# Eight looked-up tables in every half of the batch, and a stationary operand of 122 columns for the dot products

## The diff under test

Tables 21 and 25 join the six others: all eight are looked up in all eight halves, eighteen are gathered in all of them, and the separate path of the extra tables goes. In `gram` the stationary operand is columns 1 to 122 of a group rather than all 128: it leaves out the dense slot in front and the zeros behind, so `dots` has 122 rows, and the transposes of `back` have 122 columns.

```diff
+PACKED = (SPG - 1) * ROWS + TABLES
-HOT = [6, 8, 10, 11, 17, 19]
-EXTRA = [25, 21]
-MORE = 4
-GATHERED = [t for t in range(TABLES) if t not in HOT + EXTRA] + EXTRA[::-1]
+HOT = [6, 8, 10, 11, 17, 19, 21, 25]
+GATHERED = [t for t in range(TABLES) if t not in HOT]
...
             for t in range(2):
-                gather(None, t, GATHERED[:NG - NE])
-            with pool.Fori(1, MORE) as k:
+                gather(None, t)
+            with pool.Fori(1, NHALF) as k:
                 for t in range(2):
-                    gather(k, t, GATHERED[:NG - 1])
-            with pool.Fori(MORE, NHALF) as k:
-                for t in range(2):
-                    gather(k, t, GATHERED)
+                    gather(k, t)
...
                     for m in range(4):
                         group = embT[:, t, 4 * b + m, :, :]
-                        out = dots_ps[b % 2][:, m * 128:(m + 1) * 128].rearrange("p (s c) -> p s c", s=SPG)
-                        mm = nc.tensor.matmul(out[:, :, 0:COLS], group.rearrange("d s r -> d (s r)"),
+                        out = dots_ps[b % 2][0:PACKED, m * 128:(m + 1) * 128].rearrange("p (s c) -> p s c", s=SPG)
+                        mm = nc.tensor.matmul(out[:, :, 0:COLS], group.rearrange("d s r -> d (s r)")[:, 1:PACKED + 1],
                                               group[:, :, 0:COLS], start=True, stop=True)
...
-                    mm = nc.tensor.transpose(ps[:, m * 128:(m + 1) * 128],
-                                             dots[:, 2 * cp:2 * cp + 2, :].rearrange("p c g -> p (c g)"), ident[:, :])
+                    mm = nc.tensor.transpose(ps[:, m * 128:m * 128 + PACKED],
+                                             dots[0:PACKED, 2 * cp:2 * cp + 2, :].rearrange("p c g -> p (c g)"),
+                                             ident[0:PACKED, 0:PACKED])
...
                     hot(k, 4, first)
                     pair(q, 0)
                     pair(q, 1)
-                    hot(k, 5, first)
-                    for e in range(extras(kind)):
-                        extra(k, e, kind)
+                    for n in range(5, NH):
+                        hot(k, n, first)
...
-            return dots[32 * s:32 * s + 32, :, at:at + 4]
+            return dots[32 * s:min(32 * s + 32, PACKED), :, at:at + 4]
```

More of the change, by code:

```diff
@@ L48 @@
 HOT_A = 112
-HOT = [6, 8, 10, 11, 17, 19]
-EXTRA = [25, 21]
-MORE = 4
-GATHERED = [t for t in range(TABLES) if t not in HOT + EXTRA] + EXTRA[::-1]
+HOT = [6, 8, 10, 11, 17, 19, 21, 25]
+GATHERED = [t for t in range(TABLES) if t not in HOT]
 ORDER = GATHERED + HOT
-NG, NH, NE = len(GATHERED), len(HOT), len(EXTRA)
+NG, NH = len(GATHERED), len(HOT)
 TGROUPS = [list(range(a, min(a + 4, NG))) for a in range(0, NG, 4)]
@@ L86, in first_merged, with build @@
     return sum(width(i) for i in range(cp))
[L89 to L104, removed]
+def build(nc, ids_tiles, ids_hot, dense_t, tables, w1_dense, w1_pairs, b1, w2, b2, w3, y):
     fp32, f32r, i32 = mybir.dt.float32, mybir.dt.float32r, mybir.dt.int32
@@ L118, in build @@
         ids_cast = sb("ids_cast", [128, NH * HALF], i32)
-        ids_cast_extra = sb("ids_cast_extra", [128, NE, HALF], i32)
         dense = sb("dense", [D, HALF])
@@ L143, in build @@
         ident = sb("ident", [128, 128])
-        extra_hi = [sb("extra_hi", [HOT_K, HOT_CH * D], f32r), h1_hi]
-        extra_lo = [sb("extra_lo", [HOT_K, HOT_CH * D], f32r), h1_lo]
         scrap = sb("scrap", [1, 4])
@@ L175, in build @@
         onehot_ready, hot_done = sem("onehot_ready"), sem("hot_done")
-        s_cast_extra = [sem(f"s_cast_extra{e}") for e in range(NE)]
-        extra_ready, extra_done, extra_in = sem("extra_ready"), sem("extra_done"), sem("extra_in")
         hot_in = sem("hot_in")
@@ L203, in dots_part @@
             at = t * JT + 4 * b
-            return dots[32 * s:32 * s + 32, :, at:at + 4]
+            return dots[32 * s:min(32 * s + 32, PACKED), :, at:at + 4]
         def dots_bank(b, s):
-            v = dots_ps[b % 2][32 * s:32 * s + 32, :].rearrange("p (g c) -> p c g", g=4)
+            v = dots_ps[b % 2][32 * s:min(32 * s + 32, PACKED), :].rearrange("p (g c) -> p c g", g=4)
             return v[:, s * 32:s * 32 + COLS, :]
-        def turned_tables(g, kind):
-            return [n for n in TGROUPS[g] if n < NG - extras(kind)]
         jobs = [(n % RAW, HOT_K, HOT_CH * D, hot_hi[:, n, :], hot_lo[:, n, :]) for n in range(NH)]
-        jobs += [((NH + e) % RAW, HOT_K, HOT_CH * D, extra_hi[e][0:HOT_K, :], extra_lo[e][0:HOT_K, :]) for e in range(NE)]
         jobs.append((2, 128, M1 * H2, w2_hi[:, :], w2_lo[:, :]))
@@ L220, in build @@
         jobs.append((1, 128, H1, w1d_hi[:, :], w1d_lo[:, :]))
-        TJ, NJ, FOLD = NH + NE, len(jobs), len(jobs) - 1
+        TJ, NJ, FOLD = NH, len(jobs), len(jobs) - 1
         def landed(slot, through):
@@ L243, in load_cast @@
                   .then_inc(s_cast[part], 16)
[L245 to L248, removed]
             def load_dense(half):
@@ L252, in load_dense @@
                   .then_inc(s_dense, 16)
-            sources = [tables[t].rearrange("(p c) d -> p (c d)", c=HOT_CH) for t in HOT + EXTRA]
+            sources = [tables[t].rearrange("(p c) d -> p (c d)", c=HOT_CH) for t in HOT]
             sources.append(w2.rearrange("(a p) n -> p a n", p=128))
@@ L287, in _ @@
             load_job(4)
-            load_cast_extra(0, 0)
             load_job(5)
-            load_cast_extra(1, 0)
             load_job(6)
@@ L309, in load_next @@
                 load_cast(0, k + 2)
[L311 to L315, removed]
+            with sp.Fori(0, NHALF) as k:
                 load_next(k)
@@ L331, in _, with gather @@
                                base=0, pattern=[[-1, 128]], channel_multiplier=1).then_inc(s_ident, 1)
-            def gather(k, t, tables_of_half):
+            def gather(k, t):
                 if k is not None:
@@ L338, in gather @@
                 pool.nop(nofuse=True)
-                for n, table in enumerate(tables_of_half):
+                for n, table in enumerate(GATHERED):
                     pool.indirect_dma_start(
@@ L373, in look_up @@
                 return mm
[L375 to L384, removed]
             def turn_drained(k, u):
@@ L390, in turn_drained, with turn @@
                 pe.wait_ge((turned_v, turned_a)[at], count * (k - 1 if u < 0 else k) + done[at])
-            def turn(k, t, first, last, kind):
+            def turn(k, t, first, last, opening=False):
                 if first == 0:
-                    pe.wait_ge(gathered[t], 16 * gathered_through(kind, k))
+                    pe.wait_ge(gathered[t], 16 * NG * (k + 1))
                 for g in range(first, last):
                     u = t * GR + g
-                    if u >= 2 or kind != "first":
+                    if u >= 2 or not opening:
                         turn_drained(k, u - 2)
-                    for m, n in enumerate(turned_tables(g, kind)):
+                    for m, n in enumerate(TGROUPS[g]):
                         mm = nc.tensor.transpose(turn_ps[u % 2][:, m * 128:(m + 1) * 128],
@@ L530, in final, with half @@
                 return mm
-            def half(k, kind):
-                first = kind == "first"
+            def half(k, first):
                 q = None if first else k - 1
@@ L542, in half @@
                         hot(k, n, first)
-                        turn(k, 0, *parts[n - 4], kind)
-                    for e in range(NE):
-                        extra(k, e, kind)
-                        if e == 0:
-                            turn(k, 0, *parts[2], kind)
+                        if n - 4 < len(parts):
+                            turn(k, 0, *parts[n - 4], opening=True)
                 else:
@@ L551, in half @@
                     pair(q, 1)
-                    hot(k, 5, first)
-                    for e in range(extras(kind)):
-                        extra(k, e, kind)
+                    for n in range(5, NH):
+                        hot(k, n, first)
                     for m in range(M1):
                         if m < len(parts):
-                            turn(k, 0, *parts[m], kind)
+                            turn(k, 0, *parts[m])
                         layer1(q, m)
-                if kind != "rest":
-                    pe.wait_ge(extra_in, k + 1)
                 gram(k, 0)
-                turn(k, 1, 0, 2, kind)
+                turn(k, 1, 0, 2)
                 if not first:
                     layer2(q, 0, 0, M1)
-                turn(k, 1, 2, 4, kind)
+                turn(k, 1, 2, 4)
                 if not first:
                     layer2(q, 1, 0, 1)
-                turn(k, 1, 4, GR, kind)
+                turn(k, 1, 4, GR)
                 if not first:
@@ L575, in _ @@
             pe.wait_ge(s_ident, 2)
-            half(0, "first")
+            half(0, True)
             pe.wait_ge(s_consts, 48)
[L578 to L581, removed]
+            with pe.Fori(1, NHALF) as k:
+                half(k, False)
```

(55 more changed lines are left out.)

## The computation

```python
e  = stack([tbl_f[ids[:, f]] for f in range(26)], axis=1)      # 2048 x 26 x 128
sd = einsum('bfd,bd->bf', e, dense)                            # 26 dot products with the dense row
ss = einsum('bfd,bgd->bfg', e, e)                              # all pairs of tables
z  = concatenate([dense, sd, ss[:, iu, ju]], axis=1)           # upper triangle, 325 pairs
h  = concatenate([z, dense], axis=1)                           # 607 features
h  = maximum(h @ W_top1 + b_top1, 0)                           # 512
h  = maximum(h @ W_top2 + b_top2, 0)                           # 256
y  = h @ W_top3                                                # 1
```

## Baseline

| | before |
|---|---|
| median of 3 runs | 436.41 us (432.97 to 437.9) |
| profiled execution | 434.26 us, span 432.2 us |
| TensorE matmul busy | 381.4 us (88%) |
| VectorE busy | 268.8 us (62%) |
| GpSimd busy | 297.1 us (69%), 310 gathers |
| ScalarE busy | 192.1 us (44%) |
| chain that ended last | PE 41%, POOL 29%, issue 13%, DVE 10%, DMA 5% |
| mean granted clock of TensorE | 0.961 |

### Profiler output for the unedited kernel

One profiled execution on the slowest core, in us unless ns is written; L12 is line 12 of the kernel. 1 busy time (PEld: TensorE's weight loads), 2 busy tenths in 40 slices (PEclk: granted clock), 3 DMA queues, 4 the chain that ended last, 5 costly groups with the idle time before them and its releaser, 6 DMA issues.

```text
span 432.2 us, 9165 instructions
## 1 busy us (share of the span) xinstructions
PE 381.4 (88%) x3022; PEld 368.1 (85%) x3022; DVE 268.8 (62%) x847; ACT 192.1 (44%) x607; POOL 297.1 (69%) x317
## 2 busy tenths in 40 slices
PE   0738889997999999997999699997999889996987
PEld 0738779997899889987899599997899888996987
DVE  5996699264981879263971569435791639625653
ACT  2336543463336543563336343462525633373433
POOL 6777777777777677777777777777777777774000
PEclk9988999999999999998999889996999989999989
DMA  7995523312223123212241122211232122311010
GB/s 198 240 242 164 153 61 93 102 52 68 77 69 97 43 66 90 87 49 67 64 115 56 50 67 91 85 55 51 65 93 85 55 64 62 116 51 40 12 38 1
DMA packets 18121, 35.99 MB, mean 83 GB/s; under 512 B 6535, under 2 KB 9095, under 8 KB 18104
## 3 DMA queue, kind: packets, MB, share of 16 engines
q0 software_dynamic: 9920, 20.34, 17.3%
q1 hardware_dynamic: 8184, 15.45, 12.5%
HBM read 35.75 MB, written 0.01 MB: 83 GB/s over the span
## 4 chain that ended last, share of the span: by engine, by line
PE 41%; POOL 29%; issue 13%; DVE 10%; DMA 5%; ACT 1%; POOLq 0%; DVEq 0%
POOL emb L340 29%; PE hot_ps L370 16%; PE misc_ps L475 8%; PE turn_ps L401 7%; DVE dots L799 5%; DMA emb<-tbl,index 5%; DVE onehot L824 4%; PE dots_ps L420 4%; PE misc_ps L448 2%; PE misc_ps L528 1%; PE hot_ps L475 1%; PE turn_ps L475 1%; PE dots_ps L475 1%; PE misc_ps L461 1%; PE misc_ps L469 1%
## 5 line engine op out<-in xcount | busy, mean ns | idle before, releaser
L340 POOL DMA_INDIRECT emb<-tbl,index x310 | 296.3, 956 | 97.8 <-issue 94.4
L824 DVE TENSOR_SCALAR onehot<-ids_cast,row_id 125x256 fp32r<-125x256 int32 x408 | 130.8, 378 | 7.4 <-DMA ids_cast<-ids_hot 2.6
L420 PE MATMUL dots_ps<-embT 128*128 128x104 f32 x1024 | 129.6, 279 | 6.3 <-ACT embT L657 1.1
L420 PEld LDWEIGHTS dots_ps<-embT 128*128 128x128 f32 x1024 | 120.2, 191 | 15.2 <-DVE dots L799 10.6
L370 PE MATMUL hot_ps<-onehot,hot_hi 125*128 125x256 f32 x384 | 101.4, 300 | 13.9 <-DVE hot_lo L803 13.4
L370 PE MATMUL hot_ps<-onehot,hot_lo 125*128 125x256 f32 x384 | 97.3, 289 | 0.0
L657 ACT ACTIVATE dots<-dots_ps 32x104 f32<-32x104 f32 x256 | 63.8, 249 | 56.0 <-PE dots_ps L420 53.0
L370 PEld LDWEIGHTS hot_ps<-onehot,hot_hi 125*128 125x128 f32 x384 | 76.2, 198 | 14.5 <-issue 12.6
L799 DVE COPY dots<-dots_ps 32x104 f32<-32x104 f32 x256 | 65.5, 256 | 34.1 <-PE dots_ps L420 30.0
L370 PEld LDWEIGHTS hot_ps<-onehot,hot_lo 125*128 125x128 f32 x384 | 76.4, 199 | 0.0
L401 PE MATMUL turn_ps<-ident,emb 128*128 128x128 f32 x310 | 48.3, 300 | 26.5 <-DMA emb<-tbl,index 25.5
(11 more groups left out here) (118 smaller groups left out, 406.5 us busy)
## 6 DMA issues: line engine op xcount, KB each, us to landing
ids_cast<-ids_hot SPq DMA_DIRECT2D x18, 384.0 KB, 3.7
emb<-tbl,index POOLq DMA_INDIRECT x310
dots<-tbl SPq DMA_DIRECT2D x3, 448.0 KB
pairs_all<-tbl SPq DMA_DIRECT2D x3, 448.0 KB
dense<-dense_t SPq DMA_DIRECT2D x9, 128.0 KB
h<-tbl SPq DMA_DIRECT2D x2, 448.0 KB
ids_cast_extra<-ids_extra SPq DMA_DIRECT2D x5, 128.0 KB, 4.0
h<-w SPq DMA_DIRECT2D x1, 512.0 KB
```

Of the source, the lines that this page charges most:

```text
L340: pool.indirect_dma_start(emb[:, t, n * D:(n + 1) * D], None, tables[table], bass.IndirectOffsetOnAxis(index[:, t, table:table + 1], 0)).t ...
L420: mm = nc.tensor.matmul(out[:, :, 0:COLS], group.rearrange("d s r -> d (s r)"), group[:, :, 0:COLS], start=True, stop=True)
L824: out = nc.vector.tensor_scalar(onehot[0:HOT_K, n % UNITS, c, :], ids, row_id[0:HOT_K, c:c + 1], None, ALU.is_equal)
```

## A guess before measuring

Gathers bound the later halves before, TensorE after, at 48.2 us against 50.1; six periods save 11.4 us, half 1 gives back about 2, so about 9.4 us less: 427 us, range 420 to 436 us.

## On the chip

Run time went down by 3.2%.

The changed kernel takes 422.12 us, the median of 4 runs (420.15 to 423.45), against 436.25 us for the kernel before, measured beside it in 4 runs (432.97 to 437.9). The ratio is 0.968, with a 95% interval of 0.961 to 0.975: it is faster by 3.2%. The profiled execution took 420.15 us, with a span of 418.3 us against 432.2 us.

The account below looks back on a forecast made before the run.

Parts of the forecast that it names:

- GpSimd leads in the later halves: In the later halves GpSimd's forty gathers, 1.26 us each with the gap behind, set the pace at 50.4 us a half.
- TensorE's stream would be 48.2 us: From half 4 on, after the change, TensorE takes over as the limit: 45.2 + 3.8 - 0.8 = 48.2 us, against 50.1.
- Two lookups cost 3.8 us a half: From half 4 on TensorE gets two more lookups of 1.91 us each, entered in its sum as 3.8 us.
- Six periods save 11.4 us: Six periods between the transposes of tile 1, halves 2 and 3 included, shorten by 1.9 us each, 11.4 us.
- Half 1 gives back 2 us, since TensorE led there: In half 1 TensorE rather than GpSimd led, so the one lookup added there costs about 2 us.
- Six narrower columns, under 0.3 us a half: Cutting six of the 128 columns was priced at under 0.3 us a half.
- Late one-hot matrices and pairs as the way to a slower kernel: Added lookups bring back TensorE stalls, 1.5 us a period over 50.1, ending at about 447 us; slower by over 1%: 0.1.
- VectorE would not bind: Two more one-hot matrices add 5.1 us a half to VectorE's 29.4 busy of 50 us; it has room.
- the forecast of 9.4 us: Whole kernel: 11.4 us saved over six periods, about 2 us given back in half 1, about 9.4 us less.

## Looking back

### Why the prediction was right in direction and size, and where its sum went wrong

The main cause of the outcome: before, GpSimd's 40 gathers a half from half 4 on (38 in halves 1 to 3), at 1.25 us each, set a period of 50.1 us, and TensorE waited 2.9 to 4.2 us for them in each of the later ones. Moving two tables to lookups brings the gathers to 36, and TensorE's stream of 47.9 us takes over. With 40 gathers a half put back into the changed kernel, two of the tables into places that nothing reads, the period went back to 50.13 us and the kernel took 438.7 us, 1.0% more than before the change. With the narrower stationary operand alone the kernel took 435.7 us, within its noise of before (434.3 us beside it); with the lookups alone 423.8 us.

Point by point:

- *GpSimd leads in the later halves.* Right. It follows from a page that shows GpSimd busy only 69% of the span: the 0.30 us of issue behind each gather belongs to the pace, and 956 + 300 ns times 40 is the 50 us read between the transposes. The Trainium skill, Perfetto Trace Analysis, section DMA Instruction — SWDGE (GPSIMD), says that a gather's profiled time is the making of its descriptors and ends before the data have moved; the trace agrees, with 0.94 us busy for one and about 2.5 us from its start to its landing.
- *TensorE's stream would be 48.2 us.* It measured 47.9 us, in part by luck. The sum began with 45.2 us busy at a clock of 0.93. Over the window from 247 to 297 us TensorE is busy 46.5 us in the kernel before; with 40 matmuls that nothing reads ahead of each wait it is busy 49.1 us at full clock, 4.8 us of it with those matmuls, thus 44.3 us without them: the slow stretches had stretched the figure. On the other side the sum left out the short idle stretches of a full stream, 0.9 us in 48 (47.0 busy). And it took 0.8 us off for four transposes, where eight take 0.87 us at full clock, so four 0.4 us; the eight in 1.96 us that it read ran at the lower clock. With these sizes the sum is 44.3 + 3.8 - 0.4 - 0.15 + 0.9 = 48.5 us, so some 0.5 us stay unexplained.
- *Two lookups cost 3.8 us a half.* They measure 1.92 us each. With 15 of the 16 products of each left out from half 1 on (and 7 of 8 chunks of their one-hot matrices), the kernel took 403.3 us, and 36 gathers at 45.4 us a half were its limit.
- *Six periods save 11.4 us.* They save 10.3 us. The periods before were counted as 50.1 us each, on the row from 196.77 to 247.19 us; but that one ends at half 4, whose gathers are 40. Halves 2 and 3 have 38: the first period took 47.5 us (99.79 to 147.26), and the second 49.5 us, 2 us of it a standstill of GpSimd. So the six periods before were 3.1 us shorter in all than counted, and the six after 1.9 us shorter (47.9 us each, not 48.2).
- *Half 1 gives back 2 us, since TensorE led there.* This is the step that failed. In the kernel before TensorE waited 3.10 us for gathers at 99.79 us, ahead of tile 1 of half 1, so GpSimd led there too; the chain, which shows GpSimd pieces from 87.19 us on, had it as well. One lookup more takes 1.9 us, less than this wait. Up to that point the changed kernel was 1.6 us faster in its profiled execution, not 2 us slower. That size is loose, and even its sign: in the kernel that differs from the changed one only by the wider operand, the same transposes started 2.6 us later (101.00 against 98.38 us in the chain), which is 1.2 us behind the kernel before. The granted clock was 0.66 over 52 to 60 us there, behind a wait of 2.83 us for the gathers of half 0, and 1.00 in the changed kernel, behind one of 0.74 us. So who led is shown, and what half 1 saved is not.
- *The end was not priced.* It is 2.1 us shorter. In the kernel before TensorE's clock is down (0.63 over 4.5 us) behind the last wait for gathers, and nothing follows that could absorb it; with TensorE kept busy through the waits of the kernel before, the end was 1.4 us shorter and the whole run 1 us. The rest, some 0.7 us, lies ahead of the last transposes of the dots too (from there on both traces take the same, 16.9 us from 415.29 and 16.8 us from 401.54 on); two transposes fewer for tile 1 are part of it, and it was not taken apart further.
- *Six narrower columns, under 0.3 us a half.* They are worth 0.15 us a half where TensorE leads, and nothing where gathers lead.
- *Late one-hot matrices and pairs as the way to a slower kernel.* They did not come: VectorE's busy time rose from 29.4 to 33.8 us in 50, and between the lookups there is no wait for it in the chain. That VectorE would not bind holds for these, but not for the dot products of tile 1, where it is on the chain for some 6.9 us of each period after the change, and for 6.8 us before.

In sum the forecast of 9.4 us was low by about 4.5 us (13.9 us in the spans of the two profiled executions): in this pair 3.6 us of that is the part up to half 1, 2.1 us the end, and the six periods go 1.1 us the other way.

### What to carry to other kernels

When two engines work at nearly the same pace, price a move of work from one to the other with both streams, and take the longer: moving one table saved all that moving two did (422.5 against 422.1 us), because the first took the gathers from 50.1 to 47.5 us a period and the second put TensorE at 47.9 us. Count the gap behind each issue as part of the issuing engine's pace, and look for the wait at every repeat of a loop, also in the first, before calling an engine the leader there. Where a stage waits on another engine, savings of its own (here a narrower operand) are worth nothing until that wait is gone.

### What the runs showed of the hardware that was not expected

- In the kernel before, the granted clock of TensorE over the 4.5 us behind a wait read 0.50 after waits of 4.17 and 2.92 us, 0.62 to 0.64 after 3.20, 2.85 and 3.40 us, and 1.00 after one of 3.10 us. It cost nothing in the loop of the kernel before, as each next wait for gathers absorbed it, and 1.4 us at the end, where none followed. In the changed kernel with 40 gathers a half put back it was down behind waits of 1.82 and 2.14 us (0.64 and 0.62) and not behind waits of 1.93, 1.84 and 1.83 us (1.00). With the narrower operand alone, in the kernel before, it read 0.62 behind a wait of 1.97 us. Waits of nearly the same length may or may not cost it, and the longer one not always.
- GpSimd stood still for 1.95 to 2.09 us once, between the first and the second gather of tile 0 of half 3, with nothing in the profile that it waited for. Its timeline in the kernel before:

```profile
145.92 0.94 POOL L340 DMA_INDIRECT emb<-tbl,index  x1 [0.30 <-issue]
148.94 0.95 POOL L340 DMA_INDIRECT emb<-tbl,index  x1 [2.08 <-issue]
```

  It came at the same place in all four kernels with 38 gathers in that half: the one before, that one with the narrower operand alone, with TensorE kept busy through the waits, and with one table moved. It did not come in the changed kernel, whose longest such gap is 0.3 us, nor in the three made from it. It makes the period from half 2 to half 3 49.5 us with 38 gathers. Its cause was not tried.
